# One gather in 96 of a graph layer moved from GpSimd's queue to row DMAs of SyncE

**Profile.** The page is one execution under the profiler, slowest core; times in us unless marked ns, Lnnn a source line. Parts: engine busy times, 40 slices in busy tenths (PEclk is TensorE's granted clock), DMA queues, the critical chain, the costliest instruction groups (busy, mean ns, idle before and its releaser), DMA issues.

```text
span 4288.3 us, 31139 instructions
## 1 busy us (share of the span) xinstructions
PE 2796.7 (65%) x10350; PEld 2220.1 (52%) x10350; DVE 1335.6 (31%) x3047; ACT 395.4 (9%) x1156; POOL 3067.9 (72%) x3240
## 2 busy tenths in 40 slices
PE   3367767767767667677756677756666665666655
PEld 2355555555555555555534456645444544545543
DVE  8422222222222222222213433333333333333347
ACT  2310000000000000000000000000000000000010
POOL 0377777777777777777667777777777777777756
PEclk8587777777777777777778877787888878788777
DMA  6444444444444444444334444444444444444436
GB/s 185 146 118 120 121 119 119 122 119 120 121 119 121 120 119 121 120 119 120 97 107 123 125 124 125 126 124 124 127 124 123 127 123 123 127 124 124 124 103 199
DMA packets 294651, 534.91 MB, mean 125 GB/s; under 512 B 76777, under 2 KB 194457, under 8 KB 294489
## 3 DMA queue, kind: packets, MB, share of 16 engines
q0 software_dynamic: 153184, 413.34, 35.9%
q1 hardware_dynamic: 141304, 119.55, 9.4%
HBM read 480.91 MB, written 51.74 MB: 124 GB/s over the span
## 4 chain that ended last, share of the span: by engine, by line
PE 62%; issue 18%; DVE 16%; POOL 2%; ACT 0%; DMA 0%; POOLq 0%; DVEq 0%; ACTq 0%
PE ps L1004 46%; DVE sel L1289 8%; DVE acc L1428 5%; PE ps L942 4%; PE ps L850 4%; PE ps L943 3%; POOL lsrc L616 2%; PE ps L844 2%; PE ps L970 1%; PE ps L979 1%; DVE sel L1153 1%; DVE xin L1143 1%; PE ps L990 0%; PE ps L867 0%; PE ps L868 0%
## 5 line engine op out<-in xcount | busy, mean ns | idle before, releaser
L616 POOL DMA_INDIRECT big<-tab,idx x3126 | 2966.6, 949 | 1144.4 <-issue 1143.5
L1004 PE MATMUL ps<-big,sel 128*128 128x257 f32 (+1 forms) x6272 | 2064.2, 480 | 1244.9 <-issue 1087.9
L1004 PEld LDWEIGHTS ps<-big,sel 128*128 128x128 f32 x6272 | 1449.3, 244 | 1610.7 <-issue 1197.0
L1428 DVE SCALAR_TENSOR_TENSOR acc<-ps,here,acc 128x257 f32<-128x257 f32 (+1 forms) x392 | 190.0, 485 | 2803.9 <-PE ps L1004 2803.9
L1289 DVE TENSOR_TENSOR sel<-rel,ps 128x1024 f32<-128x1024 f32 x392 | 473.8, 1209 | 0.0
L942 PE MATMUL ps<-xin,Wc 128*128 128x128 f32 x784 | 208.0, 416 | 1.3 <-ACT xin L706 1.3
L942 PEld LDWEIGHTS ps<-xin,Wc 128*128 128x128 f32 x784 | 184.5, 306 | 38.3 <-issue 17.7
L1428 DVE SCALAR_TENSOR_TENSOR acc<-ps,beyond,acc 128x257 f32<-128x257 f32 (+1 forms) x392 | 186.3, 475 | 0.0
L713 ACT ACTIVATE xin<-ps,b_c 128x128 f32<-128x128 f32 x196 | 61.4, 364 | 1087.6 <-PE ps L943 1087.6
L943 PE MATMUL ps<-xin,bc_row 1*128 1x128 f32 x392 | 141.5, 457 | 0.0
L616 POOL DMA_INDIRECT lsrc<-ltab,idx x98 | 93.3, 952 | 60.5 <-DMA ltab<-lcol 30.9
(11 more groups left out here) (163 smaller groups left out, 1445.0 us busy)
## 6 DMA issues: line engine op xcount, KB each, us to landing
big<-tab,idx POOLq DMA_INDIRECT x3126, 2.8
tab<-big SPq DMA_DIRECT2D x14, 910.0 KB, 5.2
acc<-tab SPq DMA_DIRECT2D x98, 130.0 KB, 2.2
tab<-tsb SPq DMA_DIRECT2D x98, 128.0 KB, 2.7
acc<-tab SPq DMA_DIRECT2D x98, 128.0 KB, 3.6
xres<-acc SPq DMA_DIRECT2D x98, 128.0 KB
big<-xres SPq DMA_DIRECT2D x14, 896.0 KB, 7.3
xin<-in_x_dram SPq DMA_DIRECT2D x97, 128.0 KB, 2.9
```

The costliest lines, as they stand in the source:

```text
L616: return pool.indirect_dma_start(out=to, out_offset=None, in_=table, in_offset=bass.IndirectOffsetOnAxis(ap=index, axis=0))
L1004: ins = pe.matmul(sums[H % SUMS][:, 0:n_c], sel[:, H % RING * CPH + j, :], G[:, H % PORTIONS * CPG + j, 0:n_c], start=(j == 0), stop=(j == ...
L1428: dve.scalar_tensor_tensor(out=row(T, wide), in0=sums[H % SUMS][:, 0:wide], scalar=mask[:, n:n + 1], in1=row(T, wide), op0=ALU.mult, op1=A ...
```

**Timings so far.**

| | us |
|---|---|
| median of 3 runs | 4279.07 (4278.59 to 4279.96) |
| the profiled execution | 4290.07 |
| its span, first to last instruction | 4288.3 |
| GpSimd busy | 3067.9 (72%) |
| TensorE matmuls busy | 2796.7 (65%) |
| VectorE busy | 1335.6 (31%) |

**Task.**

```python
h = relu(layernorm(x))
h = h @ W_pre + b_pre                        # folded into the first convolution
for W, b in ((W1, b1), (W2, b2)):            # two convolutions
    h = h @ W
    msgs = h[src] * (dinv[src] * dinv[dst])[:, None]   # one row of 256 per edge
    h = relu(segment_sum(msgs, dst) + b)     # edges and self loops
x = x + h @ W_post + b_post
# second layer: attention values of the first edges, softmax over 4 heads, residual
```

**Patch.** In each convolution 15 of the 1563 chunks, one in 96 (`PERIOD = 6` iterations), are no longer gathered by GpSimd. Piece k (1 to 15) is chunk 7 of half 12(k+1)-1. SP loads its 128 source indices to one partition (`piece_index`, two buffers), reads them to registers in bunches of up to 8 (`BUNCH`), and issues one DMA per row into `hrow` (two buffers of 128 rows). The rows of a piece are spread over six tiles of SP's loop, 21 or 22 in each (`piece_rows`, at the end of each tile's turn, for tiles 0 to 89). TensorE waits for all 128 rows (`h_in`) at that chunk and takes it from `hrow`.

```diff
@@ -34,6 +34,8 @@
 AR = 8
 XR = 2
 OB = 4
+PERIOD = 6
+BUNCH = 8
 FB = 7
 EPS = 1e-5
 SLOPE = 0.01
@@ -122,6 +124,8 @@
         xin = sb("xin", [P, 2, FB, D])
         h = sb("h", [P, D])
         hT = sb("hT", [P, KH, P])
+        hrow = sb("hrow", [P, 2, W])
+        hidx = sb("hidx", [1, 2, P], I32)
         lcol = sb("lcol", [P, TILES, HEADS])
         lsrc = sb("lsrc", [P, EC, HEADS])
         ldst = sb("ldst", [P, EH * CPH, HEADS])
@@ -290,6 +294,8 @@
         p_col = sem("p_col")
         g_in = [sem(f"g_in{s}") for s in range(PORTIONS)]
         g_sel = sem("g_sel")
+        h_idx = [sem("h_idx0"), sem("h_idx1")]
+        h_in = [sem("h_in0"), sem("h_in1")]
         a_in = [sem(f"a_in{s}") for s in range(AR)]
         g_agg = sem("g_agg")
         g_add = sem("g_add")
@@ -354,9 +360,22 @@
         C = FULL + (REST > 0)
         whole = FULL // P * P
 
+        PIECES = (ITERS - 2) // PERIOD - 1
+        assert PERIOD * CPI * (PIECES + 1) <= FULL
+
+        def piece(n, j):
+
+            k = (n + 1) // (2 * PERIOD) - 1
+            return k if j == CPG - 1 and (n + 1) % (2 * PERIOD) == 0 and 1 <= k <= PIECES else 0
+
         def landed(H):
 
-            return 16 * sum(min(CPG, C - n % HALVES * CPG) for n in range(H % PORTIONS, H + 1, PORTIONS))
+            return 16 * sum(min(CPG, C - n % HALVES * CPG) - (piece(n % HALVES, CPG - 1) > 0)
+                            for n in range(H % PORTIONS, H + 1, PORTIONS))
+
+        def filled(c, k):
+
+            return c * len(range(2 - k % 2, PIECES + 1, 2)) + (k + 1) // 2
 
         def cols(t):
             return bass.ds(t * P, P)
@@ -491,17 +510,48 @@
                 s = T % AR
                 sp.dma_start(row(T, width(c)), (tab2 if c else tab1)[cols(t), :]).then_inc(a_in[s], 16)
 
+            def piece_index(c, k):
+
+                if 1 <= k <= PIECES:
+                    at = ((k + 1) * 2 * PERIOD * CPG - 1) * P
+                    sp.dma_start(hidx[0:1, k % 2, :], src[at:at + P].rearrange("(a e) -> a e", a=1)).then_inc(h_idx[k % 2], 16)
+
+            def piece_rows(c, t):
+
+                k, m = t // PERIOD + 1, t % PERIOD
+                if k > PIECES:
+                    return
+                if m == 0:
+                    sp.wait_ge(h_idx[k % 2], 16 * filled(c, k))
+                    n = c * HALVES + (k - 1) * 2 * PERIOD
+                    if n:
+                        sp.wait_ge(g_agg, n)
+                lo, hi = m * P // PERIOD, (m + 1) * P // PERIOD
+                for e0 in range(lo, hi, BUNCH):
+                    w = min(BUNCH, hi - e0)
+                    _, at = nc.values_load_multi_w_load_instructions(
+                        hidx[0:1, k % 2, e0:e0 + w], engines=[mybir.EngineType.SP], min_val=0, max_val=N - 1,
+                        skip_runtime_bounds_check_because="indices of edges are node numbers")
+                    for e in range(w):
+                        sp.dma_start(hrow[e0 + e:e0 + e + 1, k % 2, 0:width(c)],
+                                     (tab2 if c else tab1)[bass.ds(at[e], 1), :]).then_inc(h_in[k % 2], 16)
+                if m == PERIOD - 2:
+                    piece_index(c, k + 1)
+
             for s in range(XB):
                 sp.wait_ge(p_w[s], 16 * stored(s))
             with sp.If(bad == 0):
                 for t in range(AR):
                     load_self(0, t)
+                piece_index(0, 1)
                 for t in range(TILES + 2):
                     if t + AR < TILES:
                         sp.wait_ge(c_tmp, t + 1)
                         load_self(0, t + AR)
                     if t >= 2:
                         store_tab2(t - 2)
+                    piece_rows(0, t)
+                piece_index(1, 1)
                 for t in range(XR):
                     load_x(t, P)
                 for t in range(AR):
@@ -521,6 +571,7 @@
                         sp.wait_ge(c2_r, 16 * (t + 2))
                         sp.wait_ge(c2_h, t + 1)
                         load_self(1, t + AR)
+                    piece_rows(1, t)
                 fast_output()
             with sp.Else():
                 sp.wait_ge(s_deg, 1)
@@ -647,6 +698,8 @@
                         if H >= PORTIONS:
                             pool.wait_ge(g_agg, H - PORTIONS + 1)
                         for j in range(min(CPG, C - n * CPG)):
+                            if piece(n, j):
+                                continue
                             gather(G[:, s * CPG + j, 0:width(c)], table, idx[:, n * CPG + j:n * CPG + j + 1]).then_inc(g_in[s], 16)
                 source_values()
             with pool.Else():
@@ -1001,7 +1054,11 @@
                 if c == 0 and j % 4 == 0:
                     turn_sel(n, j // 4)
                 n_c = D if c else D + 1
-                ins = pe.matmul(sums[H % SUMS][:, 0:n_c], sel[:, H % RING * CPH + j, :], G[:, H % PORTIONS * CPG + j, 0:n_c],
+                k = piece(n, j)
+                if k:
+                    pe.wait_ge(h_in[k % 2], 16 * P * filled(c, k))
+                x_j = hrow[:, k % 2, 0:n_c] if k else G[:, H % PORTIONS * CPG + j, 0:n_c]
+                ins = pe.matmul(sums[H % SUMS][:, 0:n_c], sel[:, H % RING * CPH + j, :], x_j,
                                 start=(j == 0), stop=(j == CPH - 1))
                 if j == CPH - 1:
                     ins.then_inc(g_agg, 1)
```

**Predicted.** GpSimd's gathers were taken to bound the kernel: 15 x 1.2534 + 15 x 1.2545 = 37.6 us off the path, SP and DMA engines beside it, so 4290.07 - 37.6 = 4252.4 us profiled, 4241.5 us median; range 4236 to 4250 us.

**Effect.** The kernel now needs 0.8% less time.

| | before | changed |
|---|---|---|
| median, us | 4278.83 (4 runs) | 4242.71 (4 runs) |
| the profiled execution, us | 4290.07 | 4253.07 |
| its span, us | 4288.3 | 4251.3 |

The ratio of the changed kernel to the one before is 0.992, 95% interval 0.9908 to 0.9932. The median fell by 36.1 us, the span of the profiled execution by 37.0 us. The forecast was 4241.5 us, a fall of 37.6 us.

The account below looks back on a forecast made before the run.

Parts of the forecast that it names:

- What bounds the kernel: In both convolutions GpSimd's gathers run without pause and set the pace, 16 per tile, 20.05 us; TensorE waits for them.
- The price of a gather, 1.25 us from start to start: On GpSimd each gather left out gains 1.2534 us (first convolution) or 1.2545 us (second); 30 gain 37.6 us.
- the change of convolution: GpSimd's 33 us after the first convolution's last gather, while the last tiles are finished, was to stay unchanged.
- SP's time per tile: On SP, rows 11.1 us plus loads 1.6 us make 12.7 us per tile, range 7.5 to 26.5 us.
- one load instruction, one price of 482 ns: On SP each register load of up to 8 values costs 482 ns; three per tile come to 1.6 us.
- The rule cited from the Trainium skill: Register loads cost about 200 ns per register even in bulk; SP's loads would be 4.3 us, its work 15.4 us per tile.
- Rival B: SP becomes the bound: at 0.95 us per row 4668 us, at the upper end some 5780 us; chance 0.15.
- The limit of 0.75 us per row in the second convolution: SP has 16.1 us free per tile there, 0.75 us per row, loads included; above it SP becomes the bound.
- Rival C: GpSimd's gathers get slower, up to 1209 ns in 98 tiles of the second convolution, 25 us lost, 4267 us; chance 0.11.
- Rival D: Nothing gained: rows cost 0.80 to 0.85 us, or TensorE's wait for rows replaces the gather; 4271 to 4287 us; chance 0.05.
- DMA engines beside the path: The 3840 rows take 175 to 617 us of one engine, at most 60% busy in the convolutions: no bound.
- A gather that lands later: In the convolutions a gather is read six halves after its issue, so a later landing delays nobody.

Follow-up runs that it names:

- the removal alone: Changed kernel without SP's row loads and TensorE's wait; the 30 gathers stay left out and TensorE takes a neighbouring chunk: 4243.56 us.
- the rows alone: Changed kernel with GpSimd gathering all 3126 chunks again; SP's 3840 rows and TensorE's wait for them stay: 4279.43 us.
- four doses: Against the kernel before, one chunk in 192, 96 (the changed kernel), 80 and 64 moved to SP, the last two with aligned loads: 4263.35, 4242.71, 4235.16, 4225.55 us.
- the first six experiments: Against the changed kernel: removal without rows, rows without removal, one chunk in 192, aligned loads, one in 80, one in 64: 4243.56, 4279.43, 4263.35, 4242.44, 4235.16, 4225.55 us.
- one chunk in 64: Changed kernel with PERIOD 4, shares cut at multiples of 8 indices and semaphores per convolution, 46 gathers fewer than before: 4225.55 us.
- all eight kernels that GpSimd paces: The kernel before, the changed kernel and the first six experiments: 4225.55 to 4279.43 us.
- one chunk in 192: Changed kernel with PERIOD 12 and nothing else, 14 gathers fewer than the kernel before: 4263.35 us.
- the kernel with 0.93 us per row: Changed kernel with BUNCH = 1, one register load per row in place of one per 8 rows, same 30 gathers left out: 4621.29 us.

**Why the prediction was right, by its own steps.**

- **What bounds the kernel** was right: the removal alone gives the whole gain, the rows alone give nothing, and four doses (14, 30, 36 and 46 gathers) give 15.8, 36.1, 43.3 and 53.0 us.
- **The price of a gather, 1.25 us from start to start**, held: the two stretches of gathers lost 38.75 us, 1.1 us more than 30 gaps. In the traces of the first six experiments the pitch is 1.251 to 1.252 us, by which 30 gathers are worth 37.5 us. What is missing between 38.75 and 37.0 us is the change of convolution, which the sum took as unchanged; the range allowed some microseconds there. It took 2.0 us more. In this gap GpSimd waits while TensorE finishes the last tiles. The gap in the kernel before, in the changed kernel and with one chunk in 64 (length, TensorE busy, its mean granted clock, DMA share, GB/s):

```profile
2124.86:2159.14 34.28, 27.76 (x104) 0.70 0.10 31
2106.01:2142.30 36.29, 29.77 (x104) 0.64 0.09 27
2091.81:2124.39 32.58, 25.99 (x104) 0.76 0.10 29
```

  The products are the same 104 in each, and a mean between 0.5 and 1 says how the gap was shared between the levels 1.2 and 2.4 GHz. In all eight kernels that GpSimd paces the gap is TensorE's busy time in it and 6.5 to 6.6 us more, so it grows as less of it runs at the higher level. It goes from 32.6 to 36.4 us and not in the order of the edits: the removal alone has 34.3 us, as the kernel before, and one chunk in 192 has 36.4. A forecast can't have it to better than some 2 us, and that the total came within 1.5 us of the 37.6 is luck to that extent.
- **SP's time per tile**, 12.7 us, was close for the wrong reasons: 13.5 us were measured on the average, 11.0 to 15.3. The row was dearer in my sum than on the chip: 181 ns of address arithmetic from the earlier trace rows against 37 + 29 ns, and 241 against 228 ns for the DMA. The loads were far too cheap: 3 x 0.53 = 1.6 us against 3 x 1.46 = 4.4 us at the mean. The step that failed is "one load instruction, one price of 482 ns": a load's price goes by the number of its values and by where it starts. At the dear starts 5, 6 and 8 values took 1.33, 1.53 and 1.93 us (medians), 0.2 us for each further value; at the cheap starts 5 and 8 values both took 0.78 to 0.79 us. The rule cited from the Trainium skill, page "Runtime: NRT & Kernel Launch", section "Instruction fetch mechanics", is about 200 ns for each register, and the page gives it for loads from HBM. Here, from SBUF, the dear loads agree with it in the step from value to value, and the cheap ones don't.
- **Rival B** was the right doubt, with nearly the right price. It was put at 0.95 us per row and 4668 us; the kernel with 0.93 us per row took 4621 us, in other shares of the two convolutions than the sum has. The limit of 0.75 us per row in the second convolution, 16.1 us for a tile's rows, was a little low: with one chunk in 64 the 32 rows of a tile and their loads take 17.0 us, 0.53 us per row, and the kernel still gains, since SP's own turn shrinks to 2.9 us when it is late.
- **Rival C** (slower gathers) did not occur: medians of 946 to 949 ns and a longest of 1182 to 1215 ns, with and without the rows.
- **Rival D** (TensorE waits for rows in place of the gather) did not occur in the changed kernel: its list of waits has no wait for rows. It begins at one chunk in 64.
- **DMA engines beside the path**: the rows alone cost nothing, so their packets were hidden, whichever engine took them. The sum counted one packet per row and the queue has two; by the shares of the earlier trace rows and of the page after, SP's queue took some 350 us of engine time more, within the 175 to 617 us.
- **A gather that lands later** was to delay nobody, being "read six halves after its issue". That reason was wrong. In the kernel before, the last gather of the half that TensorE begins at 1502.27 was issued 2.8 us earlier, which is the time that a gather took to land (median, us):

```profile
1499.46 0.95 POOL L616 DMA_INDIRECT big<-tab,idx  x1 [0.30 <-issue]
...
big<-tab,idx POOLq DMA_INDIRECT x3126, 2.8
```

  The six halves are the room that GpSimd has ahead of TensorE's sums. A later landing would lengthen TensorE's wait; with the rows beside them the gathers landed no later, 2.8 us by the page of the changed kernel.

**What to carry to other kernels.**

When an engine works without pause and is waited for, the start-to-start distance of its instructions is the price of each, and moving one to an idle queue gains that and no more. What decides is the queue that takes the work: sum its whole turn between two signals, register loads priced by their values and their starts, and put it against the time between the signals, stage by stage. Keep the time between the last transfer of a piece and its reader in view as well: when the transfers are paced by the reader's own progress, too short a distance turns the two into a ring of waits that costs time beyond the queue's own.

**What the runs showed that I had not expected.**

- A register load on SP of eight values took 0.78 us when it started at a multiple of 32 bytes of the index buffer, and 1.93 us, up to 2.25, when it started 8 or 20 bytes past one; one value took 0.50 us (medians). No load of several values started 16 bytes past one.
- The DMA instruction of one row with an address from registers took SP no longer than one with a fixed address: 228 ns against 227 and 255, beside 37 + 29 ns of address arithmetic.
